# A convolution and an FFN on one core: 32 single-sample steps against Strassen's seven products over sample pairs

## The chip, the cores and the metric

The kernel runs on one core of a Trainium2 chip. The metric is the device time of one execution in microseconds (us); less is better. Engines are named TensorE (PE), VectorE (DVE), ScalarE (ACT), GpSimd (POOL) and SyncE (SP), which issues most DMAs.

## The reference

The input `x` holds 32 samples of 128 channels by 2048 positions, in float32. What is computed, cut to its core:

```python
y = conv1d(x, weight, taps=9, groups=4, pad=4) + (c @ c_weight.T)[:, :, None] + bias   # per sample 128 x 2048
f = einsum('bsd,od->bso', y, W) + ffn_bias          # W is 2048 x 2048: the bulk of the work
f = f + (y @ A[adapter].T) @ B[adapter].T           # rank 16, one of three adapters per sample, or none
out = x + f
```

Per sample the FFN is a 128 x 2048 by 2048 x 2048 product. To keep float32 accuracy, each operand is split into two float16 parts (high and low, scaled by a power of two), and high·high, high·low and low·high are summed: three float16 passes instead of one float32 product.

## The kernel before

**The FFN.** W lies in SBUF for the whole run (`wst`, 16 MB as high and low parts, overlaid on the float32 W, which was loaded there). k has 16 tiles of 128, the 2048 outputs are four column chunks of 512, each in one PSUM bank of `out_ps`. `step(n, par)` is one sample: `dense` is called 16 times for chunks 0 and 1, then 16 times for chunks 2 and 3. That is 16 x 4 x 3 = 192 products of 512 columns a sample:

```python
for c in chunks:
    nc.tensor.matmul(out_ps[:, c, :], yh, w_part(c, k, 0), start=(k == 0), stop=False)   # L958
for c in chunks:
    nc.tensor.matmul(out_ps[:, c, :], yh, w_part(c, k, 1), start=False, stop=False)      # L960
...
for c in chunks:
    nc.tensor.matmul(out_ps[:, c, :], yl, w_part(c, k, 0), start=False, stop=False)      # L964
```

**What stands between them.** With chunks 0 and 1, `a_products` (L951, L953) forms the rank-16 product t with the adapter that VectorE selected for this sample (`select_a`). t is scaled, split, stacked (`stack_t`), transposed on TensorE, and multiplied with the adapter's B rows and the bias (`lora`, L993), which VectorE selected into `bsel` (`select_b`, L666 and L668). The convolution of sample n + 1 runs in the same step, one group of 32 channels at a time: VectorE combines x (`combine_x`, L582 to L584: four even/odd combinations), ScalarE makes the high part (L406), VectorE the low part (`low_x`, L588), TensorE runs `conv` (L938, 48 products of 256 columns per sample), ScalarE copies half the result (L413), and VectorE joins the halves (`conv_out`), transposes them (L596) and makes the low part of y (L615).

**Evictions and queues.** `chunk_out` (L656) scales a bank and adds the residual, four per sample. SP's queue loads x, loads the residual and stores the result, 1 MB each per sample. GpSimd finds the maximum over the partitions (`partition_all_reduce`, L343 and L388). Every engine has its own written-out order; semaphores join them. Samples 2 to 29 run in a loop of two steps per turn.

**The head.** Sample 0 is multiplied in float32 (`dense_first`, L977) while W is bounded, scaled and split; its convolution and that of sample 1 use float32 too (L927).

## Time and profile before

| | |
|---|---|
| median of 3 runs | 1630.95 us (1630.33 to 1631.38) |
| the profiled execution | 1630.3 us, of which the span of its instructions is 1628.5 us |
| mean granted TensorE clock | 0.99 |
| TensorE busy | 97% of the span |
| VectorE, ScalarE, GpSimd busy | 74%, 23%, 3% |
| DMA | 121.56 MB, mean 75 GB/s |

### The profile page before, as it was taken

To read this page: it belongs to the slowest core of one execution; us is meant where nothing else is said; L and a number is where in the kernel's file an instruction comes from. 1 tells how busy PE (TensorE), PEld (TensorE's weight loads), DVE (VectorE), ACT (ScalarE), POOL (GpSimd) and SP (SyncE) were. 2 spreads that over 40 slices of the span, in tenths; PEclk is the share of its full clock that TensorE was granted. 3 is DMA by queue.
4 is the path that set the end of the run, shared out by engine and by line. 5 is a ranking of instruction groups with operands and counts; after the bars stand their busy time and mean duration, and the time that the engine had idled before them with its cause. 6 is when DMAs were issued, how large, how long until landed. Compare 5 with 4: busy or idle time off the path is not lost.

```text
span 1628.5 us, 23420 instructions
## 1 busy us (share of the span) xinstructions
PE 1586.8 (97%) x8808; PEld 810.6 (50%) x8808; DVE 1200.4 (74%) x2101; ACT 373.0 (23%) x480; POOL 43.8 (3%) x86
## 2 busy tenths in 40 slices
PE   7499999999999999999999999999999999999998
PEld 5344455555555555555555555555555555555554
DVE  4689787777787777777777778777778777777761
ACT  2463222222122222122222212212212122212210
POOL 1211000000000000000000000000000000000000
PEclk9799999999999999999999999999999999999999
DMA  6831221112122112122111112111212211212211
GB/s 254 251 116 40 78 78 71 53 58 77 52 77 77 52 52 77 52 77 77 61 52 67 61 68 77 65 52 64 77 52 77 77 52 52 77 52 77 77 39 39
DMA packets 28101, 121.56 MB, mean 75 GB/s; under 512 B 3632, under 2 KB 5936, under 8 KB 22960
## 3 DMA queue, kind: packets, MB, share of 16 engines
q1 hardware_dynamic: 27504, 120.12, 20.9%
q10 hardware_dynamic: 576, 1.16, 0.2%
q8 instruction: 13, 0.21, 0.1%
q14 instruction: 8, 0.07, 0.0%
HBM read 87.11 MB, written 34.16 MB: 74 GB/s over the span
## 4 chain that ended last, share of the span: by engine, by line
PE 90%; DVE 4%; issue 3%; DMA 1%; ACT 1%; POOL 1%; ACTq 0%; DVEq 0%; POOLq 0%
PE out_ps L958 26%; PE out_ps L964 26%; PE out_ps L960 26%; PE conv_ps L938 9%; PE out_ps L993 2%; DVE wst L640 1%; DMA bst<-in_lb 1%; ACT wst L458 1%; DVE bsel L668 1%; PE conv_ps L927 1%; PE t_ps L951 0%; DVE amax L545 0%; DVE xsp L588 0%; PE t_ps L953 0%; DVE yy_mem L584 0%
## 5 line engine op out<-in xcount | busy, mean ns | idle before, releaser
L958 PE MATMUL out_ps<-wst,yt_mem 128*128 128x512 f16 x1984 | 590.4, 379 | 1.6 <-DVE yy_mem L656 1.6
L960 PE MATMUL out_ps<-wst,yt_mem 128*128 128x512 f16 x1984 | 590.2, 379 | 0.0
L964 PE MATMUL out_ps<-wst,yt_mem 128*128 128x512 f16 x1984 | 589.6, 378 | 0.0
L960 PEld LDWEIGHTS out_ps<-wst,yt_mem 128*128 128x128 f16 x1984 | 192.6, 97 | 236.4 <-issue 1.9
L964 PEld LDWEIGHTS out_ps<-wst,yt_mem 128*128 128x128 f16 x1984 | 158.7, 97 | 176.2 <-issue 1.1
L958 PEld LDWEIGHTS out_ps<-wst,yt_mem 128*128 128x128 f16 x1984 | 161.0, 97 | 156.5 <-issue 3.2
L604 DVE SCALAR_TENSOR_TENSOR yy_mem<-yy_mem,yb 128x256 f32<-128x256 f32 x240 | 105.4, 480 | 169.6 <-ACT yy_mem L413 169.6
L406 ACT ACTIVATE xsp<-yy_mem,scl 128x1024 f16<-128x1024 f32 x120 | 137.8, 1149 | 374.9 <-DVE yy_mem L584 374.9
L588 DVE SCALAR_TENSOR_TENSOR xsp<-yy_mem,scl,xsp 128x1024 f16<-128x1024 f32 x120 | 153.9, 1282 | 74.3 <-ACT xsp L406 74.3
L938 PE MATMUL conv_ps<-xsp,g_sp 128*128 128x256 f16 x1440 | 176.9, 272 | 5.1 <-DVE yy_mem L596 2.6
L413 ACT ACTIVATE yy_mem<-conv_ps,es 128x512 f32<-128x512 f32 x120 | 82.4, 687 | 420.5 <-PE conv_ps L938 419.1
L668 DVE SCALAR_TENSOR_TENSOR bsel<-bst,b_mask,bsel 128x2048 bf16<-128x2048 bf16 x64 | 150.5, 2351 | 8.9 <-DVE bsel L666 4.4
L938 PEld LDWEIGHTS conv_ps<-xsp,g_sp 128*128 128x128 f16 x1440 | 136.1, 97 | 40.8 <-issue 3.4
L426 ACT ACTIVATE yt_mem<-yy_mem 128x512 f16<-128x512 f32 x124 | 78.1, 630 | 339.3 <-DVE yy_mem L596 339.3
L656 DVE SCALAR_TENSOR_TENSOR wst<-out_ps,oinv,wst 128x512 f32<-128x512 f32 x124 | 88.5, 736 | 20.2 <-PE out_ps L993 20.2
L615 DVE TENSOR_TENSOR yt_mem<-yy_mem,yt_mem 128x512 f16<-128x512 f32 x116 | 79.8, 688 | 22.1 <-ACT yt_mem L426 20.2
L607 DVE SCALAR_TENSOR_TENSOR yy_mem<-conv_ps,es,yy_mem 128x512 f32<-128x512 f32 x120 | 90.2, 751 | 4.3
L596 DVE STREAM_TRANSPOSE yy_mem<-yy_mem 128x512 f32<-128x512 f32 x124 | 88.2, 711 | 4.1
L951 PE MATMUL t_ps<-asel,yt_mem 128*128 128x32 f16 x496 | 88.8, 179 | 0.0
L953 PE MATMUL t_ps<-asel,yt_mem 128*128 128x16 f16 x496 | 84.8, 171 | 0.0
L582 DVE TENSOR_TENSOR yy_mem<-xq 128x512 f32<-128x512 f32 x120 | 81.0, 675 | 0.0
L951 PEld LDWEIGHTS t_ps<-asel,yt_mem 128*128 128x128 f16 x496 | 48.2, 97 | 58.9
(96 smaller groups left out, 813.9 us busy)
## 6 DMA issues: line engine op xcount, KB each, us to landing
xq<-in_xq SPq DMA_DIRECT2D x32, 1026.5 KB, 4.9
wst<-in_xr SPq DMA_DIRECT2D x62, 512.0 KB, 3.7
out<-wst SPq DMA_DIRECT2D x62, 512.0 KB, 2.6
wst<-in_wt SPq DMA_DIRECT2D x8, 2048.0 KB, 15.6
bst<-b_parts_scratch SPq DMA_DIRECT2D x18, 64.0 KB, 9.0
yy_mem<-in_xr SPq DMA_DIRECT2D x2, 512.0 KB, 4.5
out<-yy_mem SPq DMA_DIRECT2D x2, 512.0 KB, 2.6
xsp<-in_g SPq DMA_DIRECT2D x1, 768.0 KB, 5.2
```

The costliest lines, as they stand in the source:

```text
L406: nc.scalar.activation(xsp[:, g % 2, 0], comb, ACT.Identity, scale=scl[:, xcol(par):xcol(par) + 1]).then_inc(xh_ready, 1)
L588: nc.vector.scalar_tensor_tensor(xsp[:, g % 2, 1], comb, scl[:, xcol(par):xcol(par) + 1], xsp[:, g % 2, 0], ALU.mult, ALU.subtract).then_i ...
L596: nc.vector.transpose(transposed(n, g), conv_buf(n, g).rearrange("p (k c) -> p k c", c=GC)).then_inc(yt_ready, 1)
L604: link(nc.vector.scalar_tensor_tensor(ys[:, i * PAIRS:(i + 1) * PAIRS], yt32[:, 0:PAIRS], b, yt32[:, PAIRS:J], ALU.add, op))
L607: link(nc.vector.scalar_tensor_tensor(ys, conv_ps[:, 0, :], es[:, par:par + 1], ys, ALU.mult, ALU.add))
L656: nc.vector.scalar_tensor_tensor(both, out_ps[:, c, :], oinv[:, par, c:c + 1], both, ALU.mult, ALU.add).then_inc(evac, 1)
L668: ins = nc.vector.scalar_tensor_tensor(bsel[:], bst3[:, a, :], m, bsel[:], ALU.mult, ALU.add)
L938: last = nc.tensor.matmul(conv_ps[:, c // 2, (c % 2) * PAIRS:(c % 2 + 1) * PAIRS], g_sp[:, gp, c, g, :], xsp[:, g % 2, xp, c, :], start=(i ...
L951: return nc.tensor.matmul(t_ps[:, 0:2 * RANK], yh, asel[:, k].rearrange("p s r -> p (s r)"), start=(k == 0), stop=False)
L958: nc.tensor.matmul(out_ps[:, c, :], yh, w_part(c, k, 0), start=(k == 0), stop=False)
L960: nc.tensor.matmul(out_ps[:, c, :], yh, w_part(c, k, 1), start=False, stop=False)
L964: nc.tensor.matmul(out_ps[:, c, :], yl, w_part(c, k, 0), start=False, stop=False)
```

## The change

The samples now go in pairs. Two samples, two halves of k, and two column chunks (c and c + 2) form a 2 x 2 by 2 x 2 block product, done with seven block products in place of eight (`PROD = 7`). A pair has 7 products for each of two column halves `p`. Four samples (two pairs, `pr` = 0 and 1) make a group `G`; G = 0 to 6 have 28 slots each, alternately of pair 0 and pair 1, and G = 7 is one last pair with 14. Samples 0 and 1 stay in float32. One product is 8 k tiles x 3 passes of 512 columns:

```diff
-            def step(n, par, warm=False):
...
-                for i in range(2 * KT):
...
-                    dense(par, [0, 1] if i < KT else [2, 3], i < KT, i % KT)
+            def product(G, p, i, pr):
...
+                if i >= 2:
+                    pe.wait_ge(evac, after_slot(G, p, i - 2, pr))
...
+                pe.wait_ge(op_low[pr], op_no(G, i) + 1)
+                b = block_no(G, p, i)
+                pe.wait_ge(s_ring[b % RING], 16 * (b // RING + 1))
...
+                for k in range(KH):
+                    yh, yl = op[:, pr, tile_of(G, i), 0, k], op[:, pr, tile_of(G, i), 1, k]
+                    if with_t:
+                        a = a_of(i, k)
+                        nc.tensor.matmul(t_ps(pr, region), yh, a_sp[:, a].rearrange("p s r -> p (s r)"),
+                                         start=(k == 0), stop=False)
+                    nc.tensor.matmul(out_ps[:, bk, :], yh, w_ring[:, b % RING, k, 0], start=(fresh and k == 0),
+                                     stop=False, skip_group_check=True)
...
+            for G in range(FULL):
+                for t in range(SLOTS):
+                    product(G, t // (2 * PROD), t % (2 * PROD) // 2, t % 2)
+                    conv_at(G, t)
+            for t in range(2 * PROD):
+                product(FULL, t // PROD, t % PROD, 0)
```

**Operands.** VectorE forms the four combinations of the y blocks in place (`y_sum`, L980 and others), ScalarE their high parts (`high_op`) and VectorE their low parts (`low_op`, L963). The seven W combinations per column half are made once in the head, block row by block row (a "quad" is 128 rows of k of both halves and both chunks, 1 MB), split and stored to DRAM; 14 blocks of 2 MB. SP then streams every block into a ring of three for every group:

```diff
+            def high_w1(j):
...
+            def sum_w(j):
+                b12, b11, b22, b21 = (quad(j)[:, i * CHUNK:(i + 1) * CHUNK] for i in range(4))
+                dve.wait_ge(w_used, j + 1)
...
+                link(nc.vector.tensor_tensor(b11, b12, b11, ALU.subtract))
...
+            def low_w2(j):
...
+            def store_wo_b(j):
+                sp.wait_ge(wl2_ready, j + 1)
+                sp.dma_start(wsc_d[PROD * (j // 8) + 3:PROD * (j // 8) + 7].rearrange("i p (k m) -> p i k m", k=KH)[
+                    :, :, j % 8], wo_b[j % 2].rearrange("p i s n -> p i (s n)")).then_inc(s_wo_b[j % 2], 16)
...
+            def section(G, t):
+                if t % 2 == 0 and (G, t) != (0, 0):
+                    b = block_no(G, 0, 0) + t // 2 - 1
+                    sp.wait_ge(out_done, 8 + SLOTS * G + t)
...
+                    load_block(b + RING)
```

**Evictions.** Every product adds to one tile of 128 x 512 (`evict`), and two more per pair carry `lora` parts (`evict_extra`): 16 per pair, where before there were 8. Tiles of 256 KB are loaded and stored instead of halves of 512 KB.

**Adapters.** `select_a` and `select_b` are gone from VectorE: t is formed for all three adapters (96 and 48 columns in place of 32 and 16), a mask picks the adapter in `stack`, and GpSimd fetches the B rows with an indirect DMA (`gather_b`).

**Convolution.** A sample has two units of two channel groups each (`combine`, `high_x`, `low_x` over 128 x 2048). In a group the next group's eight units start every third slot; VectorE's own order per slot is:

```diff
+            def section(G, t):
+                if (G, t) != (0, 0):
+                    evict_slot(SLOTS * G + t - 1)
...
+                if n is not None:
+                    x_max(n)
+                m = unit_at(G, t, 0)
+                if m is not None and m % 2 == 1:
+                    combine(G + 1, m)
+                for behind, odd in ((2, 0), (3, 1)):
+                    k = unit_at(G, t, behind)
+                    if k is not None:
+                        conv_out(sample(G + 1, k // 2), 2 * (k % 2) + odd)
+                if m is not None and m % 2 == 0:
+                    x_scales(sample(G + 1, m // 2))
+                    combine(G + 1, m)
...
+                m = unit_at(G, t, 1)
+                if m is not None:
+                    low_x(G + 1, m)
+            def conv_at(G, t):
+                for behind, odd in ((1, 0), (2, 1)):
+                    m = unit_at(G, t, behind)
+                    if m is not None:
+                        conv(sample(G + 1, m // 2), 2 * (m % 2) + odd)
```

Place 1, TensorE in the middle of a sample. Before, `t_ps` is the rank-16 product and `wst` is W in SBUF:

```order
L953 MATMUL t_ps<-asel,yt_mem 128x16
L933 REGISTER_ALU
L934 ISA
L938 MATMUL conv_ps<-xsp,g_sp 128x256 x12
L958 MATMUL out_ps<-wst,yt_mem 128x512 x2
L960 MATMUL out_ps<-wst,yt_mem 128x512 x2
L951 MATMUL t_ps<-asel,yt_mem 128x32
L964 MATMUL out_ps<-wst,yt_mem 128x512 x2
```

Now, in a product that carries t (`mix_ps`); `ring` holds the streamed blocks, `ops` the operands:

```order
L1456 MATMUL out_ps<-ring,ops 128x512
L1372 MATMUL conv_ps<-front,g_sp 128x256 x12
L1445 MATMUL mix_ps<-a_sp,ops 128x96
L1447 MATMUL out_ps<-ring,ops 128x512
L1449 MATMUL out_ps<-ring,ops 128x512
L1452 MATMUL mix_ps<-a_sp,ops 128x48
```

A k tile now has three products of 512 columns into one bank, where it had six into two banks; the convolution stands behind a whole product, and there is no loop.

Place 2, VectorE around a combination of x. Before:

```order
L656 SCALAR_TENSOR_TENSOR wst<-out_ps,oinv,wst 128x512 x2
L582 TENSOR_TENSOR yy_mem<-xq 128x512
L583 TENSOR_TENSOR yy_mem<-xq 128x256
L584 TENSOR_TENSOR yy_mem<-xq 128x256
L666 TENSOR_SCALAR bsel<-bst,b_mask 128x2048
L668 SCALAR_TENSOR_TENSOR bsel<-bst,b_mask,bsel 128x2048 x2
L588 SCALAR_TENSOR_TENSOR xsp<-yy_mem,scl,xsp 128x1024
```

Now, from the end of slot 6 to slot 7 of a group (unit 2, the first of a new sample; `tiles` are the result tiles, `front` holds combined x):

```order
L1071 TENSOR_TENSOR amax<-amax 128x1
L1073 SCALAR_TENSOR_TENSOR amax<-amax,cw,cmax 128x1
L880 TENSOR_SCALAR amax<-amax 128x1
L882 TENSOR_SCALAR pw<-amax 128x1
L885 TENSOR_SCALAR inv<-pw 128x1
L887 TENSOR_SCALAR scl<-pw 128x1
L892 TENSOR_SCALAR oinv<-inv 128x2
L1090 TENSOR_TENSOR front<-xq 128x2x512
L1092 TENSOR_TENSOR front<-xq 128x2x256
L1093 TENSOR_TENSOR front<-xq 128x2x256
L1040 SCALAR_TENSOR_TENSOR tiles<-out_ps,oinv,tiles 128x512
L1100 SCALAR_TENSOR_TENSOR front<-front,scl 128x2048
```

The selections of B are gone; the scales of the sample and of its pair, the combination over twice the elements, an eviction and the low part now follow each other, right behind the `conv_out` of the unit before.

Place 3, GpSimd in the head. An `ISA` row without a tile comes where the kind of work changes. Before, with the adapter's maximum as the third maximum:

```order
L343 ISA amax<-pmax 128x1 [waits pmax_ready]
L343 ISA cmax<-cmax 128x32 [waits pmax_ready]
L343 ISA amax<-pmax 128x1 [waits pmax_ready]
L360 CAST bst<-bst 128x784 [waits s_braw]
L362 ISA
L362 TENSOR_TENSOR bst<-bst 128x784 [waits pool_chain]
L343 ISA
```

Now:

```order
L587 ISA cmax<-cmax 128x32 [waits pmax_ready]
L599 CAST y<-y 128x784 [waits s_braw]
L601 ISA
L601 TENSOR_TENSOR y<-y 128x784 [waits pool_chain]
L603 CAST y<-y 128x784 [waits pool_chain]
L605 TENSOR_TENSOR y<-y 128x784 [waits pool_chain]
L587 ISA
L587 ISA amax<-pmax 128x1 [waits pmax_ready]
L608 MEMSET y 128x6144 [waits s_bscr]
```

The adapter's maximum (the last but one row) moved behind the splitting of B and the bias. VectorE waits for it in the middle of the float32 convolutions' transposes and the maxima of W.

## Rows read from the trace of the kernel before

**Rows 1.** Page, first part: TensorE's busy time, share of span, instructions.

```profile
PE 1586.8 (97%) x8808; PEld 810.6 (50%) x8808; DVE 1200.4 (74%) x2101; ACT 373.0 (23%) x480; POOL 43.8 (3%) x86
```

**Rows 2.** Groups by line, TensorE, 500 to 1500 us.

```profile
L958 PE MATMUL out_ps<-wst,yt_mem 128*128 128x512 f16 x1323 | 392.7, 378 | 0.0
```

**Rows 3.** Timeline of TensorE inside a sample: start, length, instruction.

```profile
806.86 0.59 PE L960 MATMUL out_ps<-wst,yt_mem 128*128 128x512 f16 x2
...
807.32 0.59 PE L964 MATMUL out_ps<-wst,yt_mem 128*128 128x512 f16 x2
```

**Rows 4.** Chain that ended last, in time order: one group's convolution.

```profile
817.34 1.33 PE conv_ps L938 x12
```

**Rows 5.** Groups by line, VectorE, 500 to 1500 us.

```profile
L588 DVE SCALAR_TENSOR_TENSOR xsp<-yy_mem,scl,xsp 128x1024 f16<-128x1024 f32 x83 | 106.5, 1283 | 52.8 <-ACT xsp L406 52.8
...
L668 DVE SCALAR_TENSOR_TENSOR bsel<-bst,b_mask,bsel 128x2048 bf16<-128x2048 bf16 x42 | 98.8, 2352 | 6.5 <-DVE bsel L666 3.3 <-DVE bsel L668 3.2
...
L656 DVE SCALAR_TENSOR_TENSOR wst<-out_ps,oinv,wst 128x512 f32<-128x512 f32 x84 | 60.0, 735 | 0.0
...
L596 DVE STREAM_TRANSPOSE yy_mem<-yy_mem 128x512 f32<-128x512 f32 x83 | 59.1, 712 | 2.9
...
L582 DVE TENSOR_TENSOR yy_mem<-xq 128x512 f32<-128x512 f32 x82 | 55.4, 675 | 0.0
...
L557 DVE TENSOR_REDUCE pmax<-xq 128x1 f32<-128x2053 f32 x21 | 48.0, 2284 | 0.0
L584 DVE TENSOR_TENSOR yy_mem<-xq 128x256 f32<-128x256 f32 x82 | 34.3, 418 | 0.0
```

**Rows 6.** Groups by line, ScalarE, 500 to 1500 us.

```profile
L406 ACT ACTIVATE xsp<-yy_mem,scl 128x1024 f16<-128x1024 f32 x82 | 94.2, 1149 | 257.0 <-DVE yy_mem L584 257.0
...
L413 ACT ACTIVATE yy_mem<-conv_ps,es 128x512 f32<-128x512 f32 x83 | 57.0, 687 | 305.8 <-PE conv_ps L938 305.8
```

**Rows 7.** Timeline of TensorE, 100 to 182 us: idle time in brackets.

```profile
120.04 0.59 PE L958 MATMUL out_ps<-wst,yt_mem 128*128 128x512 f16 x2 [1.62 <-DVE yy_mem L656]
...
144.22 1.59 PE L938 MATMUL conv_ps<-xsp,g_sp 128*128 128x256 f16 x12 [2.51 <-DVE xsp L588]
```

**Rows 8.** Windows of 2 us behind that wait: busy us, granted clock.

```profile
144.00:146.00 2.00, 1.78 (x13) 1.35 (x14) 1.97 (x5) 0.36 (x1) 0.00 (x0) 0.86 0.00 0
146.00:148.00 2.00, 2.00 (x6) 0.73 (x5) 1.40 (x2) 1.36 (x2) 0.00 (x0) 0.50 0.00 0
148.00:150.00 2.00, 2.00 (x8) 0.78 (x7) 1.83 (x13) 0.00 (x0) 0.00 (x0) 0.78 0.00 0
```

**Rows 9.** Timeline of GpSimd in the head: idle time in brackets.

```profile
20.84 1.08 POOL L360 CAST bst<-bst 128x784 bf16<-128x784 f32 x1 [4.11 <-DMA bst<-in_lb]
31.34 1.66 POOL L362 TENSOR_TENSOR bst<-bst 128x784 f32<-128x784 f32 x1 [9.42 <-issue]
39.01 0.38 POOL L343 PARTITION_ALL_REDUCE amax<-pmax  x1 [6.01 <-issue]
...
55.42 5.28 POOL L370 MEMSET bst<- 128x6144 bf16 x1
```

**Rows 10.** Timeline of VectorE in the head.

```profile
55.84 4.89 DVE L545 TENSOR_SCALAR amax<-amax 128x2 f32<-128x2 f32 x1
```

**Rows 11.** Timeline of TensorE in the head (float32: two records a product).

```profile
36.55 3.67 PE L1026 MATMUL t_ps<-yt_mem 128*128 128x48 f32 x32
...
76.00 27.68 PE L977 MATMUL out_ps<-wst,yt_mem 128*128 128x512 f32 x64
```

**Rows 12.** Windows in the head; last columns: clock, DMA share, GB/s.

```profile
56.00:60.00 4.00, 0.00 (x0) 0.00 (x0) 4.00 (x1) 0.00 (x0) 4.00 (x1) 0.50 1.01 434
72.00:76.00 4.00, 4.00 (x17) 3.22 (x15) 3.88 (x12) 2.45 (x4) 1.72 (x2) 0.78 1.18 122
```

**Rows 13.** DMA queue, 800 to 1000 us: packets, MB, share of 16 engines.

```profile
q1 hardware_dynamic: 2961, 12.93, 18.3%
```

**Rows 14.** DMA issues of the page: KB each, us to landing.

```profile
out<-wst SPq DMA_DIRECT2D x62, 512.0 KB, 2.6
```

More of the change, by code:

```diff
@@ L321, in _ @@
[L321 to L330 removed]
+                for a in range(ADAPTERS):
+                    dst = bst[BIAS_ROW + part:BIAS_ROW + part + 1, a * L:(a + 1) * L].rearrange("r (p i) -> r p i", p=P)
+                    sp.dma_start(dst, src).then_inc(s_bst, 16)
@@ new lines, in _ @@
+            col(WX, PM_W0)
+            pool.wait_ge(row_ready, 1)
+            pool.wait_ge(s_table, 64)
+            for s in range(2):
+                gather_b(s, 0, s)
+            col(WX + 1, PM_W1)
+            for s in range(2):
+                pool.wait_ge(out_done, 2 * s + 2)
+                gather_b(s, 1, s)
+            for pr in range(2):
+                col(ycol(pair_no(0, pr)), PM_Y0 + pr)
+            pool.wait_ge(gl_ready, 1)
+            for s in (2, 3):
+                gather_b(sample(0, s), 0, s)
@@ L393, in _ @@
+            for G in range(FULL):
+                for t in range(SLOTS):
+                    section(G, t)
+            pool.wait_ge(out_done, after_slot(FULL, 0, 5, 0))
+            gather_b(sample(FULL, 0), 1, 0)
+            pool.wait_ge(lora_done, after_extra(FULL, 1, 0))
+            gather_b(sample(FULL, 1), 1, 1)
         @block.scalar
@@ new lines, in _ @@
+            nc.vector.memset(starts_f[:], 0.0).then_inc(ws_ready, 1)
+            for j in range(8, QUADS):
+                low_w1(j)
+                low_w2(j - 1)
+                if j == 10:
+                    y_scale(0)
+                if j == 15:
+                    y_scale(1)
+                sum_w(j)
+                if j == 10:
+                    low_op(0, 0, 0)
+                    low_op(0, 0, 1)
+                    y_sum(0, 0, 3)
+                    y_sum(0, 0, 1)
+                    for g in range(GROUPS):
+                        transpose_raw(4, g)
+                    low_op(0, 0, 3)
+                if j == 13:
+                    for g in range(GROUPS):
+                        transpose_raw(5, g)
+                    y_bound(1)
@@ L906, in _ @@
+            for G in range(FULL):
+                for t in range(SLOTS):
+                    section(G, t)
+            for t in range(2 * PROD + 1):
+                evict_slot(SLOTS * FULL + t - 1)
+                if t == 4:
+                    evict_extra(FULL, 0, 0)
+                if t == 7:
+                    evict_extra(FULL, 1, 0)
+                if t == 2:
+                    stack_t(FULL, 0, 0)
+                if t == 5:
+                    stack_t(FULL, 1, 0)
         @block.tensor
@@ new lines, in conv, with first_quad @@
+                ins.then_inc(conv_done, 1)
+            def first_quad(j):
+                p, k = j // 8, j % 8
+                pe.wait_ge(s_quad[j], 16)
+                for s in range(2):
+                    for h in range(2):
+                        for c in range(2):
+                            at = CHUNK * ((1, 3), (0, 2))[c][h]
+                            ins = nc.tensor.matmul(out_ps[:, 2 * s + c, :], y_first[:, s, KH * h + k, :],
+                                                   quad(j)[:, at:at + CHUNK], start=(k == 0 and h == 0), stop=False)
+                ins.then_inc(w_used, 1)
```

1744 lines of the change are left out of this document (1050 added, 694 removed).

## Prediction

> **What bounds the kernel now.** I read the page's busy shares first: TensorE works for 97% of the span, VectorE for 74% [rows 1]. Then the groups by line show whether that share is real: in 1000 us L958 ran 1323 times with no idle time ahead of it [rows 2]. At 64 a sample that is 20.67 samples, so 48.4 us each. The timeline gives the pieces: from the L960 pair to the L964 pair 0.46 us, in which two products of 512 columns and one t product were issued [rows 3]; a group's convolution takes 1.33 in the chain [rows 4]. A sample is 192 dense products, 4 of `lora`, 4 x 1.33 of convolution and 32 t products of about 0.03: (48.4 - 5.3 - 1.0) / 196 = 0.215 us a product. TensorE is the bound and loses nothing between samples; only fewer columns, or a new wait, can move the time.
>
> **The sum's base.** The profiled execution took 1630.3 us: the span of 1628.5 and 1.8 around it. The median is 1630.95, so no correction is made. Less than 0.2% (3.3 us) cannot be told from no change.
>
> **TensorE's own work per group of four samples.** Seven products in place of eight: 28 x 24 = 672 dense products at 0.215, 144.5. Convolutions 16 x 1.33, 21.3. `lora` 18 x 0.215, 3.9. t: 64 products of 96 columns and 64 of 48; by columns between [rows 3]'s 0.03 and 0.215, I take 0.04 and 0.03, 4.5. Transposes 0.2. Together **174.4** where four samples took 193.5. A slot is 6.2 us on average.
>
> **VectorE per group.** By [rows 5]: 32 evictions at 0.735 (23.5); 4 maxima (9.1); 8 combinations, each 1024 elements (double the 512-column row less overhead, about 1.2) and twice 512 (0.675), 2.54 (20.3); 8 low parts of 2048, as L668, 2.35 (18.8); 16 `conv_out` of a copy-half, transpose and low part, 2.2 to 2.3 (36.7); 14 `low_op` at 1.28 (18.0); 8 sums of y at about 1.2 (9.5); stacks and scales about 14. That is 150 of 174.4, or 86%. It is no bound on average. An eviction has slack too, since a product waits only for the eviction four slots back. The selections of B, 0.75 + 2 x 2.35 a sample, are gone.
>
> **The tight place: new samples at slots 7 and 19.** Unit m's combination is made around slot 3m, and its first convolution stands behind the product of slot 3m + 1. For units 2 and 6 place 2 of the order puts a whole chain into that time. From the end of the product before: eviction 0.74; TensorE's convolution for the unit ahead ends at 1.3; ScalarE's two copies at 0.69 [rows 6] to 2.75; `conv_out` to 4.95; the scales of the sample and the pair, tiny dependent instructions, 2.0, to 6.95; combination without its hidden part 2.4, to 9.3; ScalarE's high part over 2048, which begins behind the first of three pieces, 2.0 (1024 took 1.15, [rows 6]), to 11.4; low part 2.35, to 13.8. TensorE arrives after 1.3 and two products of 5.2, at 11.7. So it **waits 2.1 us, twice a group**. Behind it wait this convolution, all products behind it, and the evictions. Units without new scales save 2.0 and fit by 0.1 to 0.3.
>
> Does such a wait also cost clock? The trace of before has a wait of 1.62 with no fall behind it and one of 2.51 [rows 7], behind which the granted clock read 0.86, 0.50 and 0.78 in three windows [rows 8]: 2 x (0.14 + 0.50 + 0.22) = 1.7 us lost. 2.1 lies between, slightly nearer the second; I take the fall. Each place costs 3.8, a full group 174.4 + 7.6 = **182**. The bounds are nothing at all (the chain is 2.1 shorter than I sum it) and two more places that wait (rival 2).
>
> **Streaming.** A group moves 29.4 MB of blocks, 4.2 of x, 8.4 of tiles and 2.1 of B rows: 44 MB in 182 us, 243 GB/s. The head of before moved 434 GB/s in a window with DMA share 1.01 [rows 12]. A ring of three lets a block land in about 24 us where 2 MB at 434 take 4.8. I cost it at nothing; the cover is the ring, and without it a block is 4.8 us a slot pair.
>
> **The head.** Place 3 is on the path. Now GpSimd's adapter maximum ends at 39.4 [rows 9]. Changed: cast at 20.84 to 21.9, a switch of 9.42, subtract to 33.0, cast and subtract for the bias to 35.6, a switch of 6.0, all-reduce to 42.0. VectorE reaches `col(AX_)` near 27 and waits. Then a memset of 5.28 [rows 9] holds VectorE's small instruction, as it held a `tensor_scalar` for 4.89 [rows 10]: 47.3. Five transposes, the split of g, five maxima of W (2.29 each, [rows 5]), the split of A and the scale bring W's scale to 67.5. TensorE goes through 16 products in fp32 of 48 columns, (7.3 us in two records, 3.67 each [rows 11] if cold) 63.5 to about 72.6, then eight quads per half of `dense_first`: a 512-column fp32 product costs 0.86 (27.68 for 64 records, 32 products, [rows 11]), so eight of them per quad are 6.83. First half to 127. VectorE per quad costs about 7.15 and ends at 135.6. The exchange of banks, with transposes and scales of sample 3, restarts TensorE at about 151; the second half with two more raw convolutions (24 products of 256, 10.2 each) ends at 227; last sums 2.7 and evictions 2.8: 232.5.
>
> The stores of the W blocks are in runs of 2 KB. In the head of before, loads in runs of 256 bytes made the DMA full at 122 GB/s [rows 12], and the steady queue took 12.93 MB in 2961 packets of 4.37 KB at a share of 18.3% of 16 engines' 200 us: 198 ns each, 353 GB/s [rows 13]. On a line between them a 2 KB packet is about 105 ns, 312 GB/s. The first half must move 25 MB in 68 us, some 80 by that rate with reads of W overlapping stores; I add 3: **235.5**. The Trainium skill, "DMA: Bandwidth & Descriptors", section Specifications, says descriptors reach line rate from 512 bytes upward. By that sentence alone the 3 us go, and the sum would be 1577. No row here has a 2 KB packet.
>
> **Groups.** G = 0 starts with operands still to be made and its units three slots later: 184. G = 1 to 5: 5 x 182 = 910. G = 6 makes only four units: 163.9 and one wait of 3.8, 167.7. The last pair: 14 x 24 x 0.215 = 72.2, t and `lora` 4.4, 76.6; here a 2 MB block is used up every 5.2 to 5.5 us, at about 400 GB/s, so I take 78. Last eviction and store 3.3 (a 512 KB store lands in 2.6, [rows 14]).
>
> **Sum:** 235.5 + 184 + 910 + 167.7 + 78 + 3.3 + 1.8 = **1580**, or 3.1% less.
>
> **Rivals.**
> 1. *No wait at all.* The chain at slots 7 and 19 fits. For it: in the trace of before VectorE's own idle ahead of low parts was in part waiting for ScalarE [rows 5], and the two now overlap. Against: the sum of durations alone exceeds TensorE's arrival by 2. It gives 1580 - 13 x 3.8 = 1530.
> 2. *Other side: the x chain is late at four places, not two.* The units at slots 4, 10 and 13 fit by only 0.1 to 0.3 in my sum, which has no dispatch and no semaphore between engines. If these add 1.2 us to each chain, two more places a group wait 1.0 and lose 1.7 of clock, and the first two wait 1.2 longer: 2 x 2.7 + 2 x 1.2 = 7.8 a group, 51 over 6.5 groups: 1631, no gain. From there on it decides; at 1.6 it is 1641. Against it: a wait of 1.62 passed without a fall [rows 7].
> 3. *The head's stores are slow.* 29.4 MB of blocks at 122 GB/s [rows 12] would take 241 us, where the head leaves about 165: +60 to 75, about 1646. Between 122 and 312 it grows from there: 1610 at 160. Against: 2 KB is eight times 256 bytes.
> 4. *Blocks are late in the steady groups*, for sharing queues with gathers and tiles: 14 late by 1 us each are 14 a group, 95 in all: 1675. Against: 243 of 434 GB/s, and 24 us per block.
> 5. *The clock.* Products now change banks every 24 matmuls and meet a semaphore there; if six more boundaries a group each cost what [rows 8] shows, that is 6 x 1.7 x 6.6 = 67, about 1647. The trace of before changes banks every matmul pair at granted clock 1.00, and a 1.62 wait was without a fall. The Trainium skill, "TensorE: Matmul & The Clock Gate", section "A second HAM failure mode: psum-queue depth-cycling", tells of a kernel that cycles through PSUM banks and idles so often between bursts of products that its clock is throttled and warmed again and again. The trace of before does not show that.
> That the eighth is eaten by work added on TensorE is excluded by the count (174.4 against 193.5), so the change does what it says; only waits can undo it.
>
> **How the numbers follow.** The forecast (1550 to 1610 with its unknowns) 0.50; rival 1 0.17; rival 2 0.12; rival 3 0.11, a third of it below 1627; rival 4 0.05; rival 5 0.03; rest 0.02. The range 1535 to 1640 takes in the forecast, most of rivals 1 and 2 and the lower part of 3, and leaves out near 0.2. Faster: 0.50 + 0.17 + 0.04 of rival 3, and 0.07 of rivals 2, 4 and the rest in milder form, = 0.78; same 0.04 (rival 2 at its point of decision); slower 0.18.
>
> **What would show it.** In the trace after: the first L1447 near 235 us; L587's third all-reduce ending near 42, VectorE waiting for it; full groups of 182 (distance between the same L1447 of two groups); idle time of about 2 us ahead of L1372 in slots 7 and 19, ended by L1100, and the granted clock at 0.50 behind it, none at slots 4, 10 and 13; ring loads landing well inside 24 us; the last pair 78. Wrong would make it: L1447 waiting on the ring (a DMA), L1372 idle at more than two places, a granted clock below 1.00 away from these places, or the head's end beyond 245 with the DMA share at 1.

## The result, and the profile after

The changed kernel takes 1609.86 us (median of 4 runs, 1607.7 to 1614.03) against 1630.65 of the kernel before: a ratio of 0.9875, 95% interval 0.9854 to 0.9896. It is faster by 1.25%, where 3.1% was forecast. The time lies in the range, the direction is right, the size is not: 30 us of the expected 51 are missing. The profiled execution took 1610.5 us, 1.8 of them outside its span of 1608.7.

First, TensorE's busy share, on the page of the kernel after; [rows 1] had 97%.

```profile
PE 1504.3 (94%) x8039; PEld 787.2 (49%) x8039; DVE 1129.8 (70%) x1696; ACT 484.7 (30%) x566; POOL 95.6 (6%) x107
```

The products did get fewer: TensorE is busy for 82.5 us less. But its idle time grew from 3% of the span to 6%, 63 us more, and that took back three quarters of the gain. Where, the timeline of TensorE shows: columns are start, length, instruction, and in brackets the idle time ahead of it with what ended it. These are waits from the first Strassen product on:

```profile
240.23 0.26 PE L1445 MATMUL mix_ps<-a_sp,ops 128*128 128x96 f16 x1 [5.57 <-DVE tiles L958]
281.30 0.24 PE L1445 MATMUL mix_ps<-a_sp,ops 128*128 128x96 f16 x1 [15.61 <-issue]
332.31 1.48 PE L1372 MATMUL conv_ps<-front,g_sp 128*128 128x256 f16 x12 [3.76 <-DVE front L1100]
373.68 1.61 PE L1372 MATMUL conv_ps<-front,g_sp 128*128 128x256 f16 x12 [3.46 <-DVE front L1100]
414.27 1.49 PE L1372 MATMUL conv_ps<-front,g_sp 128*128 128x256 f16 x12 [1.77 <-DVE front L1100]
461.57 1.48 PE L1372 MATMUL conv_ps<-front,g_sp 128*128 128x256 f16 x12 [3.25 <-DVE front L1100]
...
861.92 1.75 PE L1372 MATMUL conv_ps<-front,g_sp 128*128 128x256 f16 x12 [1.99 <-DVE front L1100]
941.31 2.59 PE L1372 MATMUL conv_ps<-front,g_sp 128*128 128x256 f16 x12 [1.99 <-DVE front L1100]
...
1568.23 0.38 PE L1447 MATMUL out_ps<-ring,ops 128*128 128x512 f16 x1 [1.54 <-DMA ring<-w_blocks_scratch]
```

The pair at 861.92 and 941.31 is what was forecast for slots 7 and 19 of every full group, and the 5.57 at 240.23 are the last sums and evictions of the head (5.5 forecast). The 15.61 us at 281.30 were not forecast at all, nor the 3.25 at 461.57, at slot 1 of G = 1. To set the terms of the prediction against the trace, the groups are told apart by the start of their first t product, which stands in the timeline as in this pair:

```profile
809.30 0.21 PE L1445 MATMUL mix_ps<-a_sp,ops 128*128 128x96 f16 x1
...
991.40 0.21 PE L1445 MATMUL mix_ps<-a_sp,ops 128*128 128x96 f16 x1
```

| stretch | predicted | measured | difference |
|---|---|---|---|
| start to the first Strassen product | 235.5 | 240.2 | +4.7 |
| G = 0 | 184 | 206.5 | **+22.5** |
| G = 1 to 5 | 910 | 906.1 (182.2, 180.4, 182.1, 180.4, 181.0) | -3.9 |
| G = 6 | 167.7 | 167.8 | +0.1 |
| the last pair, to its last eviction's start | 78 | 84.3 | **+6.3** |
| behind it, and outside the span | 5.1 | 5.6 | +0.5 |
| sum | 1580.3 | 1610.5 | +30.2 |

So three quarters of the error sit in one term, the first group. VectorE and SyncE show how its long wait comes about. VectorE, around it:

```profile
247.32 2.48 DVE L963 SCALAR_TENSOR_TENSOR ops<-y,scl,ops 128x1024 f16<-128x1024 f32 x2
262.52 0.75 DVE L1040 SCALAR_TENSOR_TENSOR tiles<-out_ps,oinv,tiles 128x512 f32<-128x512 f32 x1 [12.72 <-DMA tiles<-in_xr]
263.19 1.21 DVE L973 TENSOR_TENSOR y<-y 128x1024 f32<-128x1024 f32 x1
...
280.85 0.35 DVE L990 TENSOR_TENSOR t_sel<-mix_ps,lmask_a 128x192 f32<-128x192 f32 x1
```

and SyncE's queue, which issued the transfers:

```profile
242.88 0.79 SPq L390 DMA_DIRECT2D ring<-w_blocks_scratch  x1
243.71 2.44 SPq L385 DMA_DIRECT2D out<-tiles  x4
259.00 2.21 SPq L381 DMA_DIRECT2D tiles<-in_xr  x4
261.26 4.79 SPq L390 DMA_DIRECT2D ring<-w_blocks_scratch  x2
```

The four result tiles of pair 0 still hold the last results of samples 0 and 1. Their stores stand behind a 2 MB block, their reloads behind the stores, and the first eviction waits 12.72 us for a tile. VectorE works in order, so sums, low parts, and the first `stack` (L990) come late too. L990 reads t out of PSUM, and the fifth product may not write t there before. It starts at 281.30, right behind L990's end at 281.20; the profile names no releaser for it ("issue"), so this link had to be tested.

The price of the waits in the full groups shows in windows over a whole group (columns: from and to, length, the five engines' busy times, granted clock, DMA share, GB/s). These are the two kinds that alternate:

```profile
809.30:991.40 182.10, 178.13 (x1016) 91.70 (x1014) 139.99 (x216) 55.58 (x65) 10.33 (x12) 0.98 0.68 243
991.40:1171.80 180.40, 176.44 (x1015) 90.89 (x1014) 140.00 (x216) 55.57 (x65) 10.33 (x12) 0.99 0.69 245
```

Both have two waits of 1.99. In the first the clock fell behind both, in the second behind one. The difference, 1.7 us, is the price of one fall, as [rows 8] had it. G = 1 takes as long as the first, 182.2, with other terms: three waits (3.25, 1.98, 1.99) and a granted clock of 1.00 throughout. VectorE is busy 140 us, not the 150 that were summed.

### The profile page after: what moved, and what is told of

Same layout as the page of the kernel before. It is cut to its first block, busy times and chain, and to the rows that moved or that the text cites. A ratio compares the mean times of both kernels' runs of the same rounds, so it can differ in the third digit from the quotient of the medians.

```text
span 1608.7 us, 20332 instructions
## 1 busy us (share of the span) xinstructions
PE 1504.3 (94%) x8039; PEld 787.2 (49%) x8039; DVE 1129.8 (70%) x1696; ACT 484.7 (30%) x566; POOL 95.6 (6%) x107
## 4 chain that ended last, share of the span: by engine, by line
PE 73%; DVE 11%; issue 6%; DMA 5%; ACT 4%; POOL 0%; SPq 0%; ACTq 0%; DVEq 0%; POOLq 0%
PE out_ps L1447 17%; PE out_ps L1456 17%; PE out_ps L1449 17%; PE conv_ps L1372 8%; PE out_ps L1384 6%; DVE front L1100 3%; DMA out<-tiles 2%; PE conv_ps L1360 2%; ACT front L754 2%; DMA ring<-w_blocks_scratch 2%; PE out_ps L1389 2%; PE mix_ps L1445 1%; PE mix_ps L1507 1%; DMA y<-in_lb 1%; DVE y L1113 1%
## 5 line engine op out<-in xcount | busy, mean ns | idle before, releaser
L1447 PE MATMUL out_ps<-ring,ops 128*128 128x512 f16 x1680 | 641.6, 382 | 5.2 <-DMA ring<-w_blocks_scratch 5.1
L1449 PE MATMUL out_ps<-ring,ops 128*128 128x512 f16 x1680 | 641.3, 382 | 0.0
L1456 PE MATMUL out_ps<-ring,ops 128*128 128x512 f16 x1680 | 639.2, 380 | 0.0
L1040 DVE SCALAR_TENSOR_TENSOR tiles<-out_ps,oinv,tiles 128x512 f32<-128x512 f32 x210 | 157.1, 748 | 244.0 <-PE out_ps L1456 118.4
L1456 PEld LDWEIGHTS out_ps<-ring,ops 128*128 128x128 f16 x1680 | 165.0, 98 | 201.2 <-issue 5.1
L1447 PEld LDWEIGHTS out_ps<-ring,ops 128*128 128x128 f16 x1680 | 164.4, 98 | 194.7 <-issue 8.2
L1449 PEld LDWEIGHTS out_ps<-ring,ops 128*128 128x128 f16 x1680 | 164.5, 98 | 132.5 <-issue 1.1
L1372 PE MATMUL conv_ps<-front,g_sp 128*128 128x256 f16 x1248 | 158.2, 278 | 34.8 <-DVE front L1100 34.7
L729 ACT ACTIVATE ops<-y,scl 128x1024 f16<-128x1024 f32 x105 | 116.8, 1141 | 160.5 <-issue 54.7
L1372 PEld LDWEIGHTS conv_ps<-front,g_sp 128*128 128x128 f16 x1248 | 121.9, 99 | 75.3 <-DVE front L1100 44.0
L963 DVE SCALAR_TENSOR_TENSOR ops<-y,scl,ops 128x1024 f16<-128x1024 f32 x105 | 132.6, 1277 | 37.1 <-ACT ops L729 37.1
L754 ACT ACTIVATE front<-front,scl 128x2048 f16<-128x2048 f32 x52 | 104.1, 2002 | 156.7 <-DVE front L1093 156.7
L1100 DVE SCALAR_TENSOR_TENSOR front<-front,scl 128x2048 f16<-128x2048 f32 x52 | 122.1, 2347 | 26.0 <-ACT front L754 26.0
L1445 PE MATMUL mix_ps<-a_sp,ops 128*128 128x96 f16 x480 | 99.0, 206 | 22.3 <-issue 15.6
## 6 DMA issues: line engine op xcount, KB each, us to landing
ring<-in_wq SPq DMA_DIRECT2D x12, 1024.0 KB, 11.4
```

The source lines that it names most:

```text
L729: nc.scalar.activation(operand(G, pr, i, 0), source(pr, i), ACT.Identity, scale=scl[:, ycol(j):ycol(j) + 1]).then_inc(op_high[pr], 1)
L754: nc.scalar.activation(front[:, 0:2048], front32[:, 2048:4096], ACT.Identity, scale=scl[:, X0 + n:X0 + n + 1]).then_inc(xh_ready, 1)
L963: nc.vector.scalar_tensor_tensor(operand(G, pr, i, 1), source(pr, i), scl[:, ycol(j):ycol(j) + 1], operand(G, pr, i, 0), ALU.mult, ALU.sub ...
L1040: nc.vector.scalar_tensor_tensor(tile, out_ps[:, bank(G, p, i, pr), :], oinv[:, pair_no(G, pr), p:p + 1], tile, ALU.mult, ALU.add).then_in ...
L1100: nc.vector.scalar_tensor_tensor(front[:, 2048:4096], front32[:, 2048:4096], scl[:, X0 + n:X0 + n + 1], front[:, 0:2048], ALU.mult, ALU.su ...
L1372: ins = nc.tensor.matmul(conv_ps[:, c // 2, (c % 2) * HALF_J:(c % 2 + 1) * HALF_J], g_sp[:, gp, c, g, :], xsp[:, xp, g % 2, c, :], start=( ...
```

## The experiments

All times are whole executions, medians where an interval stands, single ones otherwise. Ratios are to the kernel before, which ran at 1629 to 1630 beside them. Kernels differ from the changed kernel by the lines shown. Executions of one kernel differ by up to 10 us (the first experiment's by 1601.7 to 1611.9), so a single time says little by itself; what a change did is read from the length of a group in the trace.

**Tiles ahead of the third block.**

```diff
             store_wo_b(15)
-            load_block(2)
             for q in range(4):
...
                 load_tile(0, 0, 0, q)
+            load_block(2)
```

> On SyncE's queue in the head, the load of the third W block now stands behind the stores and loads of the result tiles of pair 0, no longer ahead of them; nothing else changes. Theory A: in the first group VectorE sat idle 12.7 us for these tiles and TensorE 15.6 us behind it, since 2 MB of block and the last W stores went ahead of 1 MB of stores and 1 MB of loads. The tiles then land about 10 us earlier, TensorE's wait of 15.6 us falls to about 3, its cold restart shrinks: 12 to 16 us less, 1594 to 1598. Theory B: VectorE's own backlog of low parts and sums ends that wait, so it only works off its list at another time: under 4 us less, 1606 to 1610. Theory C: the transfers as a whole are late, so the wait moves to the third block: no gain, and TensorE waits on the ring at its fifth product.

1604.42 us, ratio 0.986 (0.9832 to 0.9888). In its profiled execution (1601.8) the first group takes 200.5 us in place of 206.5. VectorE, then TensorE:

```profile
254.44 0.75 DVE L1040 SCALAR_TENSOR_TENSOR tiles<-out_ps,oinv,tiles 128x512 f32<-128x512 f32 x1 [6.73 <-DMA tiles<-in_xr]
```

```profile
273.22 0.24 PE L1445 MATMUL mix_ps<-a_sp,ops 128*128 128x96 f16 x1 [9.20 <-DVE t_sel L990]
```

VectorE's wait falls by 6.0 us, TensorE's by 6.4. So the tiles are a cause, but A's size is too large: the stores still need some time at a full DMA, and the tile is 6.7 late even now. Here the profile names L990.

**Scales one section earlier.**

```diff
                 if m is not None and m % 2 == 0:
-                    x_scales(sample(G + 1, m // 2))
+                    if m == 0:
+                        x_scales(sample(G + 1, 0))
                     combine(G + 1, m)
...
+                m = unit_at(G, t + 1, 0) if t + 1 < SLOTS else None
+                if m is not None and m > 0 and m % 2 == 0:
+                    x_scales(sample(G + 1, m // 2))
```

> VectorE computes the scales of a new sample (about 2 us of tiny instructions) one section earlier, behind the work of that section, no longer between the eviction and the combination of x. Nothing else changes. Theory A (the prediction's chain at slots 7 and 19): the chain gets 2 us shorter, so the waits of 1.99 us in every full group vanish, with the clock falls behind some of them: 5 to 6 us a group, 30 to 40 in all, 1570 to 1580. Theory B: the chain is bound elsewhere (ScalarE's copies or the transposes of the unit before) or the same 2 us come back at the next unit, which fitted by only 0.1 to 0.3: under 10 us, 1600 to 1610.

1580.74 us, ratio 0.9701 (0.9685 to 0.9717), at the upper edge of A. A full group from G = 2 on takes 176.0 to 176.6 us; the wait at slot 19 is gone but for 0.7 us in one group, and 1.1 of that at slot 7 are left, without a fall of the clock behind it (G = 1 keeps its 3.25 at slot 1, here with a fall behind it, and takes 182.4):

```profile
497.32 0.94 PE L1376 MATMUL conv_ps<-front,g_sp 128*128 128x256 f16 x7 [1.14 <-DVE front L1100]
```

```profile
797.70:973.70 176.00, 174.31 (x1007) 90.50 (x1014) 139.72 (x216) 55.58 (x65) 10.61 (x12) 1.00 0.70 251
```

The forecast's chain is confirmed in the main: 2 us of tiny VectorE instructions in a bad place cost 29 us, more than the whole change had gained. By the starts of the groups, 21.8 of these lie in G = 2 to 6 and 7.6 in the first group. At slot 7 only 0.85 of the 2.0 us was saved: the scales now stand ahead of an eviction in VectorE's list and fill a pause of 0.8 us; the rest still delays the chain.

**Adapter's maximum first.** GpSimd's `col(AX_, PM_A)` moves from behind the split of B to ahead of it.

> GpSimd forms the adapter's maximum ahead of splitting B and the bias, no longer behind it. Theory A: VectorE waits 16.6 us for it in the head, and W's scale comes 15 us earlier; since the first W stores still stand behind the table of B rows on SyncE's queue, about 8 of these reach the first Strassen product: 1600 to 1604. Theory B: the head is bound by SyncE's queue or by TensorE's 32-bit products alone: within 3 us of no change, 1607 to 1612. Theory C: the split of B comes later by its wait for the adapter's maximum and delays the table, and with it the W stores: 3 to 6 us longer.

1601.54 us, ratio 0.9829 (0.9813 to 0.9845): the gain of 8 that A gave. In the kernel after, GpSimd and VectorE had read:

```profile
42.79 0.38 POOL L587 PARTITION_ALL_REDUCE amax<-pmax  x1 [10.39 <-issue]
```

```profile
43.20 0.18 DVE L1169 TENSOR_TENSOR cmax<-cmax 128x16 f32<-128x16 f32 x1 [16.57 <-POOL amax L587]
```

Now the maximum ends at 20 us. Of VectorE's 16.6 us about half reach the first Strassen product. It starts at 229.0; with the maximum where it was, it starts between 235.5 and 241.5 in nine profiled executions (the kernel after and eight of these experiments, five of them with the tiles ahead of the third block), so the 4.7 us of the head in the table above are inside that scatter.

**An eighth of the stream.** `load_block` brings columns 0 to 1023 of 8192 from the fourth block on; the other seven eighths are left out, and the result with them.

> Left out: every load of a W block after the first three brings 1024 of its 8192 columns, so the output is wrong and only the time counts; 25.7 of 29.4 MB a group are gone. Theory A (streaming is hidden by the ring except in the last pair): full groups stay at 180.4 us within 0.5, the first group keeps its wait of about 15 us, only the last pair loses its waits on the ring, about 5 us: 1603 to 1606. Theory B: the transfers slow the groups (x, tiles and B rows land late): more than 1 us a group, under 1598.

1600.5 us, 2.5 below A's. The first group's wait is 15.86, so the later blocks are no part of it. G = 2 to 5 take 180.42, 178.75, 180.41 and 180.43; 178.75 is a group in which neither wait cost clock, 1.7 below one in which one did. The stream costs the groups nothing. The last pair takes 78.2 in place of 84.3, and has no wait on the ring. The groups by line of TensorE from some 7 us ahead of the last pair to its end, first of the kernel after, then of this one (idle ahead and its releaser at the end):

```profile
L1447 PE MATMUL out_ps<-ring,ops 128*128 128x512 f16 x122 | 46.2, 379 | 5.2 <-DMA ring<-w_blocks_scratch 5.1
```

```profile
L1448 PE MATMUL out_ps<-ring,ops 128*128 128x512 f16 x122 | 46.2, 379 | 0.2
```

**First group: eviction behind the sums.**

```diff
-                if (G, t) != (0, 0):
+                if (G, t) not in ((0, 0), (0, 1)):
                     evict_slot(SLOTS * G + t - 1)
...
                         low_op(0, 0, 5)
+                        evict_slot(0)
```

> Only VectorE's order in the first group: the eviction of the first product stands behind the sums and low parts of its section, no longer ahead of them; the tiles still land late. Theory A (the late tile costs through VectorE's order: eleven instructions that need no tile stand behind the one that does): these run in the 12.7 us in which VectorE waits, so TensorE's wait of 15.6 us in front of the fifth product falls to 7 to 10. Theory B (the fifth product waits for the eviction itself, that is for its PSUM bank): the wait stays above 14.

1605.21 us. The tiles are nearly as late as before (the first eviction starts 20.8 us behind the first product, before 22.3), yet the wait is 6.35, and the first group 200.6:

```profile
271.60 0.24 PE L1446 MATMUL mix_ps<-a_sp,ops 128*128 128x96 f16 x1 [6.35 <-issue]
```

B falls: the first eviction is over at 261.6 at the latest, 10 us before the fifth product starts, so that product does not wait for the bank. It starts right behind L990 (271.15 to 271.50), as before. What made the late tile dear was the work queued behind it.

**First group: stack first** (with the tiles ahead of the third block).

```diff
+                if (G, t) == (0, 3):
+                    stack_t(0, 0, 0)
                 if m is not None and m % 2 == 0:
                     x_scales(sample(G + 1, m // 2))
...
-                    if t - pr == 3:
+                    if t - pr == 3 and (G, t) != (0, 3):
```

> On top of the tiles ahead of the third block: in the first group the first stack (VectorE's reading of t out of PSUM) stands ahead of the scales and the combination of x in its section. Theory A (TensorE's fifth product waits for t's PSUM region, which VectorE's first stack instruction frees): the remaining wait of 9.2 us gets shorter by those 3.0 us, to about 6.2. Theory B (it waits for the low part or a bank, and the stack only happens to end at that time): it stays at 8.5 to 9.5.

1614.07 us, the first group 207.6: no gain, and a new wait:

```profile
271.39 0.24 PE L1447 MATMUL mix_ps<-a_sp,ops 128*128 128x96 f16 x1 [7.53 <-DVE t_sel L990]
281.17 0.27 PE L1406 MATMUL mix_ps<-eye,t_stack 128*128 128x128 bf16 x1 [3.63 <-DVE t_sel L990]
```

The wait for t's region is shorter by 1.7 than in the first experiment, not by 3.0, but the transposition of t (L1406) now waits in the same product, for the stack of the other pair. More than was saved came back 10 us on. The larger part of the loss is the clock: the first group loses 12.3 us to it, against 7.1 in the first experiment, and G = 1 another 4.3, against none. Neither expectation foresaw either.

**First group: all three edits.**

> The three edits of the first group together: tiles ahead of the third block, the eviction behind the sums, the stack ahead of the combination. Theory A: the wait of 15.6 us all but vanishes (0 to 2 us) and with it the fall of the clock behind it; the first group takes 186 to 190 us in place of 206.5, 1588 to 1593 in all. Theory B (VectorE's list in the first group is simply too long): what is saved at the fifth product comes back at the convolutions of the group, which wait 3.8, 3.5 and 1.8 us now: first group above 195, total above 1597.

1605.97 us, ratio 0.9853 (0.9837 to 0.987), the first group 200.65. The gains do not add. The product starts at once, and the transposition waits instead; TensorE, then VectorE ahead of that:

```profile
276.53 0.26 PE L1407 MATMUL mix_ps<-eye,t_stack 128*128 128x128 bf16 x1 [5.46 <-DVE t_sel L990]
```

```profile
274.17 1.28 DVE L963 SCALAR_TENSOR_TENSOR ops<-y,scl,ops 128x1024 f16<-128x1024 f32 x1 [3.11 <-ACT ops L729]
...
276.04 0.35 DVE L990 TENSOR_TENSOR t_sel<-mix_ps,lmask_a 128x192 f32<-128x192 f32 x1
```

Theory A, my own, falls here. B's numbers hold, but not its way: the convolutions' waits are what they were (3.76, 3.47 and 1.77). VectorE no longer waits for a tile and still works from 241 to 271 us with one pause of 1.27, and behind that it waits 3.11 for ScalarE. Two runs take this apart.

**Shorter sums** (on the three edits).

```diff
+                if G == 0 and (pr == 1 or which in (2, 4)):
+                    a11, a12, a21, a22 = a11[:, 0:64], a12[:, 0:64], a21[:, 0:64], a22[:, 0:64]
```

> On top of the three edits of the first group. Left out: six combinations of y that VectorE forms in the first group's sections 0 to 2 are made over 64 of 1024 elements, which takes 6.7 us out of its list. Theory A (VectorE's list in the first group sets its pace): the wait of 5.5 us in the fifth product falls to under 1, and the first group from 200.6 to 193 to 196 us. Theory B (the wait is ScalarE's or the transfers'): it stays above 3.5 us.

1593.77 us, first group 195.9. The wait is 3.79, just within B: 6.7 us less of work shortened it by 1.7. The list is not all of it. The length of the group lies where A had it, but for another reason: of the 4.7 us, 3.2 are clock and 0.9 idle time (table below).

**ScalarE's high part first** (on the three edits).

```diff
+                if (G, t) == (0, 3):
+                    high_op(0, 1, 2)
                 m = unit_at(G, t, 0)
                 if m is not None:
                     high_x(G + 1, m)
...
-                    if t == 3:
-                        high_op(0, 1, 2)
```

> On top of the three edits of the first group: ScalarE makes the high part of an operand ahead of that of the combined x in the fourth section of the first group, no longer behind it. Theory A (VectorE idles 3.1 us for that high part, in order, and with it the second stack): TensorE's wait of 5.5 us falls to 2 to 3.5 us. Theory B (VectorE's list alone): it stays at 5 or more.

1591.79 us, first group 192.65. The wait is 2.84: by 2.6 of the 3.11 us that VectorE had waited.

```profile
267.35 0.27 PE L1407 MATMUL mix_ps<-eye,t_stack 128*128 128x128 bf16 x1 [2.84 <-DVE t_sel L990]
```

So ScalarE's order is a cause beside VectorE's. The first group gained 8.0, though, three times what the wait did. The windows of 2 us over the group (from and to a tenth of a us) tell why, with TensorE's busy time in each times (1 - granted clock) as what the clock took:

| first group of | length | TensorE idle | lost to the clock | the rest |
|---|---|---|---|---|
| the kernel after | 206.5 | 24.8 | 6.6 | 175.1 |
| tiles ahead of the block | 200.6 | 19.3 | 7.1 | 174.3 |
| eviction behind the sums | 200.6 | 15.7 | 9.8 | 175.1 |
| tiles ahead, and stack first | 207.6 | 20.2 | 12.3 | 175.1 |
| all three edits | 200.7 | 14.5 | 11.4 | 174.9 |
| and shorter sums | 196.0 | 13.6 | 8.2 | 174.3 |
| and ScalarE's high part first | 192.7 | 12.6 | 5.6 | 174.5 |

The rest is TensorE's own work, 174.3 to 175.1 in every row. The three edits did take 10.3 us of idle time away, and the clock took 4.8 back; the last edit saved 1.9 of idle time and 5.8 of clock. How much clock a group loses is thus a term of the order of the waits, and it does not follow their length. In both of the last two runs the first product starts at 235.5 and in the run of the three edits at 241.5, within the head's scatter, so their whole times differ by that too.

**All edits, and the load of sample 4 earlier.**

```diff
             for j in range(QUADS):
+                if j == 8:
+                    sp.wait_ge(conv_done, 12)
+                    load_x(4)
                 store_wo_a(j)
...
                 if j == 9:
-                    sp.wait_ge(conv_done, 12)
-                    load_x(4)
```

> All edits that removed a wait, together: first group (tiles, eviction, stack), scales a section early, the adapter's maximum first, and one more: the load of sample 4 stands ahead of the first W stores of the second half on SyncE's queue, for which TensorE waits 3.5 us in the head. If the waits add up: 1609.9 - 29 - 8 - 20 - 3 = 1550, from 1545 to 1556. If they share a cause or the last pair's transfers become later: 1557 to 1570.

1559.16 us, ratio 0.9571 (0.9555 to 0.9587), 9 above the sum, in the second of the ranges. The wait for sample 4 falls from 3.5 us to 0.2, and the first product starts at 226.0, 3.0 earlier than with the adapter's maximum alone. What is missing to 1550 is in the first group: 191.5, where the sum had counted on some 20 us less than 206.5 and on the gains of the convolutions' waits as well.

**Combination first.** On all edits; for every later unit, `combine` stands ahead of `conv_out`:

```diff
-                if m is not None and m % 2 == 1:
+                if m is not None and m > 0:
                     combine(G + 1, m)
...
-                if m is not None and m % 2 == 0:
-                    if m == 0:
-                        x_scales(sample(G + 1, 0))
+                if m is not None and m == 0:
+                    x_scales(sample(G + 1, 0))
                     combine(G + 1, m)
```

> On top of all edits: with a new sample, the combination of x stands ahead of the joining of the unit before (conv_out) in VectorE's section, as it does for a sample's second unit. Theory A (the chain of the prediction, of which 1.1 us are left at slot 7): these six waits go, full groups fall from 176.0 to 174.9, 1550 to 1554 in all. Theory B (conv_out is now late, and the next convolution waits for its buffer): groups stay at 176 or grow.

1541.3 us, ratio 0.9455 (0.944 to 0.9471), 9 us better than A. Full groups from G = 2 on take 174.43, with no wait and no fall:

```profile
763.70:938.10 174.40, 173.98 (x1007) 90.70 (x1014) 139.69 (x216) 55.48 (x65) 10.27 (x12) 1.00 0.71 253
```

That is TensorE's own work as summed ahead (174.4). The first group falls from 191.5 to 184.7, which A had not counted; G = 1 takes 179.2, with a wait of 3.22 at slot 1.

**Best.** The last two together.

> All edits of the runs so far that shortened a wait, in one kernel: the combination of x first, and in the first group ScalarE's high part of the operand ahead of that of the combined x. Theory A: TensorE's remaining wait of 5.8 us in the first group falls to about 3 and the fall of its clock behind it goes or shrinks: 1541.3 less 3 to 8, 1533 to 1538. Theory B: with the combination moved, VectorE's list bounds the first group and nothing is left to gain: 1540 to 1543.

1539.81 us (1538.87 to 1540.03), ratio 0.9447 (0.9431 to 0.9463). The first group is 180.9, its wait 1.90, as A has it; but the medians differ by 1.5 and not by 3 to 8: the first product starts 1.2 us later, and of the rest only the group's 3.8 were to be had. The time lies just below B's range and above A's. G = 1 still takes 179.5, with 3.24 of wait at slot 1: that is left to be had. This kernel beats the one before by 5.5% and the changed one by 4.4%.

## Why the prediction was right or wrong

**Wrong: the first group.** The step that failed is "G = 0 starts with operands still to be made and its units three slots later: 184." It was a round number with no sum behind it, while every full group had a chain worked out. The order held all of it: tile loads behind stores behind a block on SyncE's queue; the eviction first in VectorE's section; the stack behind a combination. Measured, 206.5: 175.1 of own work, 24.8 idle (15.6 at the fifth product, 9.0 at three convolutions) and 6.6 lost to the clock. Runs show the mechanism: earlier tiles (9.20 us of that wait left) or the eviction behind the sums (6.35) each take 6 us from the group, and ScalarE's order 8 more on top of the three edits, 5.8 of them by the clock. In the best kernel the group takes 180.9. The three slots reach into G = 1 too. When it begins, at 446.7, VectorE is still joining and transposing the last unit of the group before (until 447.3; at the start of G = 2 it has no such work), and the first convolution of G = 1 waits 3.25; that this is the cause was read from the trace and not tried. Left open: what the stores cost apart from the block, which is worth 6.0 of the 12.7 us that the tile was late, and why equal waits cost clock in one run and not in another.

**Mis-sized: the last pair.** 78 was TensorE's 76.6 and 1.4 for the ring. It took 84.3. With an eighth of the stream it takes 78.2, so the stream costs 6.1, of which the trace shows 5.1 as waits on the ring. From 1552 to 1596 us the DMA share was 1.00 at 408 GB/s:

```profile
1552.00:1596.00 44.00, 38.75 (x178) 16.90 (x177) 6.92 (x13) 0.88 (x3) 1.89 (x2) 1.00 1.00 408
```

The ring put the waits off to the end of the pair, and did not remove them. I had worked out "about 400 GB/s" and still charged 1.4.

**Mis-sized: the head, and for other reasons.** The adapter's maximum was read well: 42.0 forecast, 43.2 measured, and the memset held VectorE's `lmask_a` for 4.48. One term counted half of what is there: 16 float32 products of 48 columns at 7.3 us, where the changed head makes 32, for both samples, at a granted clock of 0.50:

```profile
60.74 13.80 PE L1507 MATMUL mix_ps<-y,ops 128*128 128x48 f32 x64 [3.16 <-DVE ops L899]
```

(Eight products of 27.68 / 32 us are 6.92 a quad, too, and not 6.83.) An earlier start took some of it back, and the second half began at 154.2, not 151. The 3 us for W's stores are not there: TensorE never waited for a quad. In their place it waited 3.48 for sample 4, whose load stood behind such stores on SyncE's queue; with the load ahead of them that wait is 0.2. So the 4.7 are 3.2 and 3.5 more, 3 less, and 1.0 of small terms; part of the agreement is luck, and all of it is within what the head's start scatters.

The packets themselves can now be priced. From 150 to 168 us this queue carried only W stores (packets, MB, share of 16 engines):

```profile
q1 hardware_dynamic: 938, 1.86, 27.6%
```

0.276 x 16 x 18 us / 938 = 85 ns for a 2 KB packet, 374 GB/s, or 86% of the 434 of [rows 12], not the 105 ns drawn between [rows 12] and [rows 13]. That line had a wrong end: the loads of [rows 12] at 122 GB/s were in runs of 512 bytes (256 columns of bf16), not of 256. The DMA view of the kernel before, 72 to 76 us:

```profile
DMA packets 1008, 0.49 MB, mean 122 GB/s; under 512 B 115, under 2 KB 1006, under 8 KB 1006
```

From 512 bytes the line would give some 119 ns, farther still from 85. The Trainium skill, "DMA: Bandwidth & Descriptors", section Specifications, has line rate from 512 bytes upward. At 2 KB this case comes near to that; at 512 bytes, 122 of 434 GB/s at a DMA share of 1.18 do not agree with it. Those loads write 16 rows each, and no run here tells the size from the narrow target.

**Right: the full groups, and some luck in G = 1.** 182 forecast, 181.2 on average, with two waits of 1.99 at the forecast slots (2.1 forecast), ended by L1100. The chain holds step by step. At slot 7 of G = 3 the product before ends at 848.10:

```profile
848.10 1.47 PE L1372 MATMUL conv_ps<-front,g_sp 128*128 128x256 f16 x12
855.02 1.22 DVE L1090 TENSOR_TENSOR front<-xq 128x1024 f32<-128x1024 f32 x1
857.47 2.00 ACT L754 ACTIVATE front<-front,scl 128x2048 f16<-128x2048 f32 x1 [6.51 <-DVE front L1093]
859.51 2.35 DVE L1100 SCALAR_TENSOR_TENSOR front<-front,scl 128x2048 f16<-128x2048 f32 x1 [1.41 <-ACT front L754]
```

Scales done after 6.9 us (6.95 forecast), combination 9.4 (9.3), high part 11.4 (11.4), low part 13.8 (13.8), TensorE there after 11.8 (11.7). Only ScalarE begins behind the last piece of the combination, not the first, which takes no more time. Own work is 174.4 against 174.43, and G = 6 met its 167.7. "I take the fall" was half right: of the ten waits of 1.98 or 1.99 the clock fell behind six, behind neither the 3.25 of G = 1 nor the 2.60 of G = 5, and behind none of the 1.14 of the second experiment. G = 1 met 182 by luck: an extra wait in place of two falls.

**The rivals.** No wait at all: no, the chain was late as summed. Late at four places: not at slots 4, 10 and 13; a third place, slot 1, is late in G = 1 alone. Slow stores: no. (Their price of 1610 at 160 GB/s should have been about 1600: 29.4 MB take 184 us at that rate, 19 more than the 165 there are.) Late blocks: not in the steady groups, only in the last pair. The clock at boundaries between products: the group of 174.4 us above has 28 of them and a granted clock of 1.00. What the Trainium skill tells of PSUM queue cycling ("TensorE: Matmul & The Clock Gate", section "A second HAM failure mode: psum-queue depth-cycling"), a clock that falls for the short pauses between bursts of products, shows in no full group here. There the falls stand behind waits for x alone.

## What to carry to other kernels

Work out the first and the last round of a pipeline as carefully as the steady one: these two made 29 of the 30 us of this error (22.5 + 6.3), the first by the order of its queue and of two engines (what stands ahead of the first thing that somebody waits for), the last by a rate that the DMA did not hold; the groups that were worked out missed by 4. On an in-order engine, put the instruction whose input may be late behind those that need nothing late, and tiny dependent instructions where the engine idles; here such orders, with those of SyncE's queue and of GpSimd, were worth 70 us (1609.86 to 1539.81), the change as made 21. When edits to one wait do not add, look for a second engine's order inside the list of the first, and sum idle time and clock apart.

## What the runs showed that I had not expected

- Two microseconds of scale instructions on VectorE, moved by one section, gave 29 us (1609.86 to 1580.74), and one more reordering 18 (1559.16 to 1541.3); the change as made gave 21.
- The same wait of 1.99 us cost 1.7 us of clock in some groups and nothing in others; a wait of 3.25 cost none in the changed kernel and about 3 in the second experiment.
- A packet of 2 KB took 85 ns, one of 512 bytes in the head of before 75 (1.177 x 16 x 4 us / 1008), and the steady queue's, of 4.37 KB on average, 198 [rows 13]: up to 2 KB a packet's time hardly grew with its size here, beyond that about in proportion.
